# A vision tower layer on 8 cores: the calls of all four compute engines in another order, and twelve net of its rounding, back and dequantizing steps moved from GpSimd to VectorE

## The chip, the cores and the metric

The kernel runs on 8 cores of one Trainium2 chip, each core on 8 of the 64 images, with no traffic between cores. The metric is the device time of the slowest core in microseconds (us), the median of several executions. Engines are named as the profile names them: PE (TensorE), DVE (VectorE), ACT (ScalarE), POOL (GpSimd), SP (SyncE, which here only issues DMAs).

## The reference, cut to what matters

```
h = patches(x) @ W.T + b ; class token in front ; + pos_enc    # 64 images x 37 tokens x 256
a = layernorm(h) ; xt = layernorm(a)*ln_w + ln_b ; prev = xt one token back
K, V = mix(xt, prev, mk) @ Wk, mix(xt, prev, mv) @ Wv ; R = sigmoid(mix(xt, prev, mr) @ Wr)
S[t] = S[t-1]*decay + K[t]
h = h + a + (R * (S*first + K)*V) @ Wo
f = layernorm(h)
hid = silu(q(f) @ q(w_gate).T) * (q(f) @ q(w_up).T)            # inner width 704
out = h + f + q(hid) @ q(w_down).T
```

`q` is a blockwise rounding to the eight FP4 magnitudes: each 16 neighbours of the last axis share a scale (largest magnitude / 6), are divided by it, rounded to the grid, and multiplied by it again. Weights and activations both go through it.

## The kernel before, in words

A core has 296 tokens in three tiles of 111, 111 and 74 (3, 3 and 2 images). The mixing part works on two groups: group 0 is tile 0 (111 tokens), group 1 is tiles 1 and 2 (185).

`q` runs on 18 units of data. Units 0 to 3 are the gate and up weights (`gu_nat`, 128 x 768 three times, and 128 x 512 for unit 3), units 4 and 5 the down weights (`dn_nat`, 128 x 704), units 6 to 8 the three token tiles (`u2`, up to 111 x 256), units 9 to 17 the hidden activations `hid`, three pieces (256, 256 and 192 wide) of each tile. Unit u goes through a fixed chain of calls, each of which waits on the semaphore `s_q[u]` that the one ahead of it raises:

- `block_max`, `block_scale`, `block_inverse`, `scaled` on DVE (the largest of each block into PSUM, the scale into SBUF, its inverse into PSUM, and the data times the inverse);
- `magnitude` on ACT (the absolute value times 2^22 as bf16 into `q_abs`);
- `magic` on DVE (a maximum on the bf16 tile);
- the rounding step `round_by_m` (data + `q_abs`), the back step `back_by_m` (`q_abs` - data) and the dequantizing step `dequant` (times the scale). These three are written once as helpers (L317, L323, L329) and called on DVE or on POOL, unit by unit. Their operands all lie in SBUF. Units 6, 7 and 17 have fused rounding and back steps, which only DVE runs.

After its dequantizing step a unit is transposed on PE (`turn_weights`, `turn_down`, `turn_x`, `turn_h`), ACT copies the result out of PSUM, and for the gate and up weights and the tokens a second part with the remainder follows (`leave_rest`, `weights_rest`, `leave_x_rest`, `x_rest`). `gate_up(j, p)` are the fp32r matmuls of tile j and piece p, `gate` the silu on ACT, `hidden` the product on DVE, `down(j, p)` the last matmuls, `result(j)` the sum on DVE ahead of the store.

The mixing part ahead of that: `embed(j)` on PE, statistics on DVE (`embed_stats`, `embed_mean`, `embed_variances`), four small POOL operations (`ln1_small`), `norm` on ACT, `turn_z` on PE, `affine` and `own_part` on ACT, `mix(g, m)` on DVE (xt of the previous token times 1-m, added to the own part), `project(g, kind)` on PE, then on DVE `scan`, `sum_and_key`, `times_value`, `times_receptance`, on PE `mix_out(j)`, and again statistics (`mixing_*`, with `ln3_small` on POOL). R needs no `mix`: its weights are scaled by `scale_weights` on ACT.

Each engine runs its calls in the order in which they stand in its block; nothing is reordered. Semaphores tie the engines, and PSUM banks are handed round by two fixed tables (`A_ORDER` on banks 5 to 7 for the mixing part, `B_ORDER` on banks 0 to 3 for the rest): a job takes its bank when the job ahead of it in that bank has been read out. So `mix_out(1)` for instance needs the bank that `keep_residual(0)` releases. The DMAs are all issued by SP at the start, in one order.

Of the kernel before, what the change touches and what calls it, by code (L numbers as in the profile page):

```python
# [142 lines left out]
def build(nc, patches, w_embed, vectors, w_mix, pos_enc, pos_add, w_gate_up, w_down, out):  # L143
# [3 lines left out]
    with ctx:  # L147
# [185 lines left out]
        def _(pool):  # L333
# [55 lines left out]
            constants()  # L389
            positions()  # L390
            back_by_m(0)
            dequant(0)
            ln1_small(0)
            round_by_m(1)
            ln1_small(1)
            dequant(1)
            ln1_small(2)
            round_by_m(2)
            back_by_m(2)
            dequant(2)  # L400
            round_by_m(5)
            round_by_m(3)
            dequant(5)
            dequant(3)
            ln3_small(0)
            round_by_m(4)
            back_by_m(4)
            ln3_small(1)
            dequant(4)
            ln3_small(2)  # L410
            dequant(7)
            round_by_m(8)
            back_by_m(8)
            dequant(8)
            back_by_m(9)
            dequant(9)
            round_by_m(11)
            round_by_m(10)
            back_by_m(11)
            dequant(11)  # L420
# [5 lines left out]
            round_by_m(14)  # L426
            back_by_m(14)
            dequant(14)
            dequant(13)
            round_by_m(15)  # L430
            round_by_m(16)
            dequant(15)
            dequant(16)
# [3 lines left out]
        def _(act):  # L437
# [162 lines left out]
            load_vectors()  # L600
            negative_identity()
            decay_tables()
            first_factors()
            magnitude(0)
            magnitude(1)
            norm(0)
            weights_out(0, 0)
            weights_out(0, 1)
            residual(0)
            scale_weights(2)  # L610
            magnitude(2)
            norm(1)
            affine(0)
            residual(1)
            own_part(0, 0)
            norm(2)
            residual(2)
            own_part(0, 1)
            receptance(0)
            affine(1)  # L620
            affine(2)
            magnitude(5)
            magnitude(3)
            own_part(1, 0)
            magnitude(4)
            own_part(1, 1)
            receptance(1)
            weights_out(1, 0)
            silu_table()
            weights_rest(0, 1)  # L630
            weights_rest(1, 0)
            weights_rest(0, 0)
            weights_out(1, 1)
# [4 lines left out]
            weights_rest(1, 1)  # L638
            magnitude(6)
            weights_rest(2, 0)  # L640
            weights_out(3, 0)
            weights_rest(2, 1)
            weights_out(3, 1)
            x_norm(1)
            weights_rest(3, 0)
            x_out(0)
            keep_residual(1)
            weights_rest(3, 1)
            x_rest(0)
            magnitude(7)  # L650
            x_norm(2)
            down_out(1)
            down_out(3)
            gate(0, 0)
            keep_residual(2)
            magnitude(8)
            gate(0, 1)
            x_out(1)
            gate(0, 2)
            x_rest(1)  # L660
            magnitude(9)
            down_out(2)
            down_out(0)
            gate(1, 0)
            x_out(2)
            magnitude(11)
            magnitude(10)
            gate(1, 1)
            h_out(0, 0)
            x_rest(2)  # L670
            magnitude(12)
            gate(1, 2)
            gate(2, 0)
            h_out(0, 2)
# [4 lines left out]
            h_out(0, 1)  # L679
            h_out(1, 0)  # L680
# [7 lines left out]
            h_out(2, 2)  # L688

        @block.vector  # L690
        def _(dve):
# [178 lines left out]
            others()  # L870
# [3 lines left out]
            round_by_m(0)  # L874
            block_max(1)
            embed_stats(0)
            block_scale(1)
            embed_mean(0)
            block_inverse(1)
            embed_variances(0)  # L880
            scaled(1)
            block_max(2)
            block_max(3)
            magic(1)
            embed_stats(1)
            block_scale(2)
            block_inverse(2)
            embed_mean(1)
            block_scale(3)
            scaled(2)  # L890
            embed_variances(1)
            block_inverse(3)
            back_by_m(1)
            embed_stats(2)
            embed_mean(2)
            block_max(4)
            embed_variances(2)
            block_scale(4)
            magic(2)
            block_inverse(4)  # L900
            block_max(5)
            scaled(4)
            block_scale(5)
            mix(0, 0)
            block_inverse(5)
            mix(0, 1)
            scaled(5)
            scan(0)
            scaled(3)
            magic(5)  # L910
            sum_and_key(0)
            magic(3)
            times_value(0)
            times_receptance(0)
            mix(1, 0)
            back_by_m(5)
            mix(1, 1)
            back_by_m(3)
            mixing_stats(0)
            scan(1)  # L920
# [5 lines left out]
            times_receptance(1)  # L926
            block_max(6)
# [3 lines left out]
            mixing_stats(1)  # L931
            mixing_mean(1)
            mixing_variance(1)
            round_fused(6)
            back_fused(6)
            dequant(6)
            mixing_stats(2)
            block_max(7)
            mixing_mean(2)
            block_scale(7)  # L940
            mixing_variance(2)
            block_inverse(7)
            scaled(7)
            round_fused(7)
            block_max(8)
            back_fused(7)
            block_scale(8)
            block_inverse(8)
            hidden(0, 0)
            scaled(8)  # L950
            block_max(9)
            block_scale(9)
            magic(8)
            block_inverse(9)
            hidden(0, 1)
            scaled(9)
            block_max(10)
            hidden(0, 2)
            block_scale(10)
            magic(9)  # L960
            block_max(11)
            block_inverse(10)
            block_scale(11)
            round_by_m(9)
            block_inverse(11)
            scaled(11)
            scaled(10)
            hidden(1, 0)
            magic(11)
            block_max(12)  # L970
            magic(10)
            block_scale(12)
            block_inverse(12)
            hidden(1, 1)
            scaled(12)
            block_max(13)
            back_by_m(10)
            magic(12)
            hidden(1, 2)
            block_scale(13)  # L980
            block_max(14)
            block_inverse(13)
            block_scale(14)
# [3 lines left out]
            scaled(14)  # L987
            magic(13)
            block_max(15)
            hidden(2, 1)  # L990
            block_scale(15)
            magic(14)
            block_max(16)
            back_by_m(13)
            block_scale(16)
            block_inverse(15)
            block_inverse(16)
            scaled(15)
            scaled(16)
            magic(15)  # L1000
            hidden(2, 2)
            magic(16)
            block_max(17)
            result(0)
            back_by_m(15)
            back_by_m(16)
            block_scale(17)
            block_inverse(17)
            scaled(17)
            round_fused(17)  # L1010
            back_fused(17)
# [4 lines left out]
        def _(pe):  # L1016
# [192 lines left out]
            embed(0)  # L1209
            embed(1)  # L1210
            turn_weights(0)
            embed(2)
            turn_z(0)
            leave_rest(0, 0)
            leave_rest(0, 1)
            keep_busy(5, "wt", 1, 0)
            turn_weights(1)
            project(0, 'r')
            turn_z(1)
            turn_z(2)  # L1220
            project(0, 'k')
            project(0, 'v')
            project(1, 'r')
            mix_out(0)
            project(1, 'k')
            leave_rest(1, 0)
            project(1, 'v')
            turn_weights(2)
            leave_rest(1, 1)
            mix_out(1)  # L1230
            leave_rest(2, 0)
            turn_weights(3)
# [7 lines left out]
            turn_down(1)  # L1240
            turn_down(3)
            gate_up(0, 0)
            gate_up(0, 1)
            turn_x(1)
# [80 lines left out]
```

## Time and profile before

| | |
|---|---|
| median of 3 runs | 79.75 us (79.42 to 80.1) |
| the profiled execution | 79.76 us |
| its span on the slowest core (core 6) | 77.7 us |
| spans of the 8 cores | 76.2 to 77.7 us |
| PE busy | 62.9 us (81%) |
| DVE busy | 59.0 us (76%) |
| POOL busy | 45.8 us (59%) |
| ACT busy | 44.0 us (57%) |

The span runs from the first to the last instruction of a core; the 2.1 us between it and the time of the execution lie around it. Busy means that an instruction of the engine is recorded as running; an instruction that is held up after its start counts as busy too.

### The profile page before, as it was taken

The page shows a single profiled execution, that of the slowest core. Times are in us where ns is not written, and L with a number is a line of the kernel's source. Part 1 is how long each engine was busy: PE and PEld are TensorE (multiplying, and loading weights), DVE is VectorE, ACT ScalarE, POOL GpSimd, SP SyncE. Part 2 cuts the span into 40 slices and gives each one's busy share as a digit, 9 for nine tenths or more (in the row PEclk, how much of TensorE's full clock was granted, in tenths as well). Part 3 has the DMA queues.
Part 4 walks back from the last instruction along what each step waited for, and adds up shares of the span by engine and source line. Part 5 has one row for each costly group of instructions (what it writes and reads, how often), then busy time and mean ns, then how long its engine had stood idle before and what let it go on. Part 6 is the DMA issues. An engine that isn't in the chain of part 4 may idle for free. (4 is left out here: it accounts for less than half of the span.)

```text
span 77.7 us, 1174 instructions; the slowest of 8 cores (76.2 to 77.7 us)
## 1 busy us (share of the span) xinstructions
PE 62.9 (81%) x332; PEld 50.4 (65%) x332; DVE 59.0 (76%) x158; ACT 44.0 (57%) x128; POOL 45.8 (59%) x82
## 2 busy tenths in 40 slices
PE   0990399999994925899987399799999999999930
PEld 0980377788693914898887297678878578555510
DVE  0085604199999999999999979679999999996020
ACT  4999000019969690485992897996865654333200
POOL 6100049562899998076358699922858998984000
PEclk9999999999999999759999999999999999999996
DMA  0969999998100000000000000000000000020201
GB/s 11 292 153 245 273 318 326 361 315 297 75 0 0 13 0 0 0 8 0 0 0 0 0 0 0 0 0 8 0 0 0 0 0 0 0 59 0 59 0 39
DMA packets 2405, 5.54 MB, mean 71 GB/s; under 512 B 440, under 2 KB 1120, under 8 KB 2272
## 3 DMA queue, kind: packets, MB, share of 16 engines
q1 hardware_dynamic: 2256, 5.47, 23.8%
q8 instruction: 2, 0.03, 0.2%
q10 hardware_dynamic: 144, 0.01, 0.1%
q14 instruction: 3, 0.02, 0.1%
HBM read 5.18 MB, written 0.30 MB: 71 GB/s over the span
## 5 line engine op out<-in xcount | busy, mean ns | idle before, releaser
L1045 PE MATMUL bank<-w_t,patch_t 128*111 128x256 f32 (+1 forms) x36 | 11.0, 468 | 3.2 <-DMA patch_t<-in_patches 3.2
L1138 PE MATMUL bank<-gu_t,x_dqt 128*111 128x512 f32 (+3 forms) x54 | 12.8, 383 | 0.0
L1045 PEld LDWEIGHTS bank<-w_t,patch_t 128*111 128x111 f32 (+1 forms) x36 | 7.5, 212 | 5.9 <-DMA patch_t<-in_patches 3.5
L1138 PEld LDWEIGHTS bank<-gu_t,x_dqt 128*111 128x111 f32 (+1 forms) x54 | 8.4, 164 | 2.3
L1168 PE MATMUL bank<-dn_t,h_dqt 128*111 128x256 f32 (+3 forms) x36 | 9.1, 386 | 0.0
L707 DVE TENSOR_REDUCE bank<-gu_nat 128x48 f32<-128x768 f32 (+1 forms) x4 | 3.5, 890 | 7.0 <-DMA gu_nat<-in_w_gate_up 7.0
L529 ACT ACTIVATE q_abs<-gu_nat 128x768 bf16<-128x768 f32 (+1 forms) x4 | 3.2, 794 | 9.8 <-DVE gu_nat L726 9.8
L1084 PE MATMUL bank<-mixed,att_t 128*128 128x111 f32 (+1 forms) x32 | 5.6, 323 | 3.0 <-DVE mixed L793 2.0
L734 DVE TENSOR_SCALAR q_abs<-q_abs 111x256 bf16<-111x256 bf16 (+5 forms) x15 | 6.9, 459 | 1.2 <-ACT q_abs L529 0.9
L1030 PE MATMUL bank<-ident 128*128 128x128 f32 x30 | 5.7, 360 | 2.0 <-POOL cst L344 2.0
L1084 PEld LDWEIGHTS bank<-mixed,att_t 128*128 128x128 f32 x32 | 4.9, 205 | 3.4 <-issue 3.3
L793 DVE SCALAR_TENSOR_TENSOR mixed<-xt,one_minus,mixed 128x108 f32<-128x108 f32 (+1 forms) x8 | 6.7, 882 | 0.0
L1168 PEld LDWEIGHTS bank<-dn_t,h_dqt 128*111 128x111 f32 (+3 forms) x36 | 5.3, 164 | 2.1 <-issue 1.1
L1030 PEld LDWEIGHTS bank<-ident 128*128 128x128 f32 x30 | 5.2, 266 | 2.0 <-POOL cst L344 2.0
L329 POOL TENSOR_TENSOR hid<-hid,q_scale 111x256 f32<-111x256 f32 (+3 forms) x9 | 5.5, 620 | 1.7 <-DVE hid L753 1.0
L329 POOL TENSOR_TENSOR gu_nat<-gu_nat,q_scale 128x768 f32<-128x768 f32 (+1 forms) x4 | 5.5, 1385 | 1.0 <-DVE gu_nat L323 0.9
L356 POOL TENSOR_TENSOR pos<-pos,pos_b 128x256 f32<-128x256 f32 x1 | 0.7, 722 | 8.5 <-DMA pos_b<-in_pos_add 8.5
L529 ACT ACTIVATE q_abs<-hid 111x256 bf16<-111x256 f32 (+3 forms) x9 | 3.5, 398 | 3.8 <-DVE hid L726 3.8
L720 DVE RECIPROCAL bank<-q_scale 111x16 f32<-111x16 f32 (+6 forms) x18 | 5.4, 306 | 0.2
L317 POOL TENSOR_TENSOR gu_nat<-gu_nat,q_abs 128x768 f32<-128x768 f32 (+1 forms) x3 | 4.4, 1480 | 1.8 <-DVE q_abs L734 1.8
L317 POOL TENSOR_TENSOR dn_nat<-dn_nat,q_abs 128x704 f32<-128x704 f32 x2 | 3.3, 1638 | 3.3 <-DVE q_abs L734 3.3
L317 POOL TENSOR_TENSOR hid<-hid,q_abs 111x256 f32<-111x256 f32 (+2 forms) x7 | 4.8, 696 | 0.5 <-DVE q_abs L734 0.2
(107 smaller groups left out, 160.4 us busy)
## 6 DMA issues: line engine op xcount, KB each, us to landing
gu_nat<-in_w_gate_up SPq DMA_DIRECT2D x3, 384.0 KB, 8.4
att_t<-in_w_mix SPq DMA_DIRECT2D x1, 1024.0 KB, 11.6
w_t<-in_w_embed SPq DMA_DIRECT2D x2, 384.0 KB, 6.8
dn_nat<-in_w_down SPq DMA_DIRECT2D x1, 704.0 KB, 12.6
patch_t<-in_patches SPq DMA_DIRECT2D x2, 333.0 KB, 7.9
gu_nat<-in_w_gate_up SPq DMA_DIRECT2D x1, 256.0 KB, 9.2
patch_t<-in_patches SPq DMA_DIRECT2D x1, 222.0 KB, 8.5
out<-res SPq DMA_DIRECT2D x2, 96.0 KB
```

What stands on the lines that cost most here:

```text
L317: engine.tensor_tensor(v, v, q_abs[u][0:n, :], ALU.add).then_inc(s_q[u], 1)
L329: engine.tensor_tensor(blocks(v), blocks(v), q_scale[u][0:n, :].unsqueeze(2).broadcast_to([n, nb, BLK]), ALU.mult).then_inc(s_q[u], 1)
L529: nc.scalar.activation(q_abs[u][0:n, :], value[u], ACT.Abs, scale=MAGIC).then_inc(s_q[u], 1)
L707: nc.vector.tensor_reduce(q_max[u][0:n, :], blocks(value[u]), AX.X, ALU.max, apply_absolute_value=True).then_inc(s_q[u], 1)
L720: nc.vector.reciprocal(q_inv[u][0:n, :], q_scale[u][0:n, :]).then_inc(s_q[u], 1)
L734: nc.vector.tensor_scalar(q_abs[u][0:n, :], q_abs[u][0:n, :], 1.5 * MAGIC, None, ALU.max).then_inc(s_q[u], 1)
L793: nc.vector.scalar_tensor_tensor(own, prev, one_minus[:, m, k:k + 1], own, ALU.mult, ALU.add).then_inc(s_mixed, 1)
L1030: nc.tensor.matmul(banks[bank][:, 0:P], ident[:, :], ident[:, :], start=True, stop=True)
L1045: nc.tensor.matmul(ps[0:n, 0:C], patch_t[:, at:at + n], w_t[:, c, :], start=(c == 0), stop=False)
L1084: last = nc.tensor.matmul(ps[:, d * w:(d + 1) * w], att_t[:, m, k, d * P:(d + 1) * P], mixed[:, m, k, lo:hi], start=(k == 0), stop=(k == K ...
L1138: last = nc.tensor.matmul(ps[0:n, 0:2 * cn], x_dqt[a][:, j, k, 0:n], gu_t[w][:, k, 2 * c0:2 * (c0 + cn)], start=(k == a == w == 0), stop=( ...
L1168: last = nc.tensor.matmul(ps[0:n, 0:C], h_dqt[0:rows, j, c, 0:n], dn_t[0:rows, c, :], start=(c == 0), stop=(c == IC - 1))
```

## The change

Every engine's list of calls is written in another order; SP's is untouched, and so are `A_ORDER`, `B_ORDER`, all helpers and every semaphore value. Of the rounding, back and dequantizing steps 16 go from POOL to DVE: back 0, rounding 2, rounding 4, rounding 5, dequantizing 4, dequantizing 5, rounding 8, back 8, back 9, rounding 11, dequantizing 11, rounding 14, dequantizing 14, dequantizing 13, rounding 16 and dequantizing 16. Four go from DVE to POOL: back 3, back 5, back 10 and back 13. On POOL 26 such steps are left of 38. The rest of the diff is order; two lines of it stand for the many:

```
@@ block.vector
             round_by_m(0)
+            back_by_m(0)
+            others()
...
+            mix(0, 0)
+            embed_stats(2)
+            magic(2)
...
+            round_by_m(2)
```

On PE, the place between the projection of R and that of V for group 0 (`own_w`, `prev_w`: projection of R; `z`: `turn_z`; `mixed,att_t`: projections of K and V, 4 rows each; `ident,gu_nat`: `turn_weights(1)`). Before:

```order
L1180 MATMUL bank<-ident,gu_nat 128x128 x6
L1072 MATMUL bank<-xt,own_w 128x111
L1074 MATMUL bank<-xt,prev_w 128x3x36 x2
L1076 MATMUL bank<-xt,own_w 128x111
L1072 MATMUL bank<-xt,own_w 128x111
L1074 MATMUL bank<-xt,prev_w 128x3x36 x2
L1076 MATMUL bank<-xt,own_w 128x111
L1056 MATMUL bank<-ident,z 128x111 x2
L1056 MATMUL bank<-ident,z 128x74 x2
L1084 MATMUL bank<-mixed,att_t 128x111 x8
```

After, on the same engine at the same place:

```order
L1072 MATMUL bank<-xt,own_w 128x111
L1074 MATMUL bank<-xt,prev_w 128x3x36 x2
L1076 MATMUL bank<-xt,own_w 128x111
L1072 MATMUL bank<-xt,own_w 128x111
L1074 MATMUL bank<-xt,prev_w 128x3x36 x2
L1076 MATMUL bank<-xt,own_w 128x111
L1056 MATMUL bank<-ident,z 128x74 x2
L1056 MATMUL bank<-ident,z 128x111 x2
L1084 MATMUL bank<-mixed,att_t 128x111 x4
L1180 MATMUL bank<-ident,gu_nat 128x128 x6
L1084 MATMUL bank<-mixed,att_t 128x111 x4
```

The transposes of weight unit 1 have moved from ahead of all three projections to between K and V.

On DVE, from the last statistics of the embedding on to the first mix (`var`: variances; `dn_nat`: the down weights; `mixed`: `mix`). Before:

```order
L769 BN_STATS stats<-bank 74x6
L774 MEMSET mark 128x1
L775 BN_AGGR mv<-stats 74x2
L707 TENSOR_REDUCE bank<-dn_nat 128x44
L782 SCALAR_TENSOR_TENSOR var<-cst,mv 74x2
L714 TENSOR_SCALAR q_scale<-bank 128x44
L734 TENSOR_SCALAR q_abs<-q_abs 128x768
L720 RECIPROCAL bank<-q_scale 128x44
L707 TENSOR_REDUCE bank<-dn_nat 128x44
L726 SCALAR_TENSOR_TENSOR dn_nat<-dn_nat,bank 128x704
L714 TENSOR_SCALAR q_scale<-bank 128x44
L793 SCALAR_TENSOR_TENSOR mixed<-xt,one_minus,mixed 128x3x36 x2
```

After, on DVE (all line numbers of this file are 12 lower from here on; L317 is the rounding step):

```order
L714 SCALAR_TENSOR_TENSOR gu_nat<-gu_nat,bank 128x768
L323 TENSOR_TENSOR gu_nat<-q_abs,gu_nat 128x768
L781 SCALAR_TENSOR_TENSOR mixed<-xt,one_minus,mixed 128x3x36 x2
L757 BN_STATS stats<-bank 74x6
L722 TENSOR_SCALAR q_abs<-q_abs 128x768
L762 MEMSET mark 128x1
L763 BN_AGGR mv<-stats 74x2
L702 TENSOR_SCALAR q_scale<-bank 128x32
L770 SCALAR_TENSOR_TENSOR var<-cst,mv 74x2
L317 TENSOR_TENSOR gu_nat<-gu_nat,q_abs 128x768
L695 TENSOR_REDUCE bank<-dn_nat 128x44
L781 SCALAR_TENSOR_TENSOR mixed<-xt,one_minus,mixed 128x3x36 x2
```

The first mix now stands ahead of the statistics of the last tile and of all work on the down weights, and the rounding of unit 2 has come to DVE, ahead of the second mix.

On DVE, where tile 0's token unit is finished (`u`), the down weights now follow on the same engine:

```order
L741 SCALAR_TENSOR_TENSOR u<-q_abs,u 111x256
L329 TENSOR_TENSOR u<-u,q_scale 111x256
L317 TENSOR_TENSOR dn_nat<-dn_nat,q_abs 128x704
L329 TENSOR_TENSOR dn_nat<-dn_nat,q_scale 128x704
L695 TENSOR_REDUCE bank<-u 111x16
L826 BN_STATS stats<-bank 74x6
```

Before, the same engine had there:

```order
L753 SCALAR_TENSOR_TENSOR u<-q_abs,u 111x256
L329 TENSOR_TENSOR u<-u,q_scale 111x256
L838 BN_STATS stats<-bank 74x6
L707 TENSOR_REDUCE bank<-u 111x16
```

Two 704-wide steps have come in ahead of the next tile's quantization.

## Rows read from the trace of the kernel before

**Rows 1.** The page, part 1: busy time of each engine, share, instructions.
```profile
PE 62.9 (81%) x332; PEld 50.4 (65%) x332; DVE 59.0 (76%) x158; ACT 44.0 (57%) x128; POOL 45.8 (59%) x82
```

**Rows 2.** The page, part 4: the chain that ended last, by engine.
```profile
DVE 18%; PE 13%; POOL 7%; ACT 3%; issue 2%; DVEq 0%
```

**Rows 3.** Timeline of DVE and POOL, 23 to 30 us (start, duration, engine, line, operation).
```profile
23.38 1.20 DVE L782 SCALAR_TENSOR_TENSOR var<-cst,mv 74x2 f32<-74x2 f32 x1
...
26.01 1.64 POOL L317 TENSOR_TENSOR gu_nat<-gu_nat,q_abs 128x768 f32<-128x768 f32 x1
...
26.86 0.92 DVE L793 SCALAR_TENSOR_TENSOR mixed<-xt,one_minus,mixed 128x108 f32<-128x108 f32 x1
...
27.70 1.80 DVE L793 SCALAR_TENSOR_TENSOR mixed<-xt,one_minus,mixed 128x108 f32<-128x108 f32 x1
27.73 1.65 POOL L323 TENSOR_TENSOR gu_nat<-q_abs,gu_nat 128x768 f32<-128x768 bf16 x1
```

**Rows 4.** The page, part 5: groups by line; count, then busy us and mean ns.
```profile
L734 DVE TENSOR_SCALAR q_abs<-q_abs 111x256 bf16<-111x256 bf16 (+5 forms) x15 | 6.9, 459 | 1.2 <-ACT q_abs L529 0.9
...
L793 DVE SCALAR_TENSOR_TENSOR mixed<-xt,one_minus,mixed 128x108 f32<-128x108 f32 (+1 forms) x8 | 6.7, 882 | 0.0
```

**Rows 5.** The instructions of line L793: duration ns min/median/max, first and last start us.
```profile
L793 DVE SCALAR_TENSOR_TENSOR mixed<-xt,one_minus,mixed x8: 317/656/1799, 26.9 to 38.4; 128x108 f32<-128x108 f32 x4, 128x180 f32<-128x180 f32 x4
```

**Rows 6.** Timeline of DVE, single rows between 18 and 70 us.
```profile
18.56 0.35 DVE L734 TENSOR_SCALAR q_abs<-q_abs 128x768 bf16<-128x768 bf16 x1
...
35.55 1.15 DVE L831 SCALAR_TENSOR_TENSOR rkv<-r_sb,skv_sb 128x222 f32<-128x222 f32 x1
...
46.36 0.87 DVE L747 SCALAR_TENSOR_TENSOR u<-q_abs,u 111x256 f32<-111x256 bf16 x1
...
63.32 0.22 DVE L734 TENSOR_SCALAR q_abs<-q_abs 111x256 bf16<-111x256 bf16 x1
...
68.23 1.21 DVE L323 TENSOR_TENSOR hid<-q_abs,hid 74x256 f32<-74x256 bf16 x2
```

**Rows 7.** Windows: stretch and length, then busy us of PE, PEld, DVE, ACT, POOL.
```profile
15.17:71.41 56.24, 49.75 (x287) 40.56 (x286) 53.27 (x148) 36.86 (x115) 40.06 (x56) 0.97 0.09 29
```

**Rows 8.** Groups by form: the rounding and back steps on either engine, mean ns.
```profile
L317 POOL TENSOR_TENSOR gu_nat<-gu_nat,q_abs 128x768 f32<-128x768 f32 x2 | 3.3, 1642 | 1.5 <-DVE q_abs L734 1.5
...
L323 POOL TENSOR_TENSOR dn_nat<-q_abs,dn_nat 128x704 f32<-128x704 bf16 x1 | 1.5, 1536 | 0.1
...
L323 POOL TENSOR_TENSOR hid<-q_abs,hid 111x256 f32<-111x256 bf16 x2 | 1.4, 684 | 1.0 <-DVE hid L317 1.0
```

**Rows 9.** The same view, DVE.
```profile
L323 DVE TENSOR_TENSOR gu_nat<-q_abs,gu_nat 128x768 f32<-128x768 bf16 x1 | 0.9, 941 | 0.0
...
L323 DVE TENSOR_TENSOR dn_nat<-q_abs,dn_nat 128x704 f32<-128x704 bf16 x1 | 0.9, 880 | 0.0
...
L323 DVE TENSOR_TENSOR hid<-q_abs,hid 111x256 f32<-111x256 bf16 x2 | 0.8, 410 | 0.0
```

**Rows 10.** Timeline of PE; in brackets the idle time before a row and its releaser.
```profile
29.61 1.11 PE L1084 MATMUL bank<-mixed,att_t 128*128 128x111 f32 x8 [1.99 <-DVE mixed L793]
...
44.03 1.10 PE L1095 MATMUL bank<-att_t,rkv 128*111 128x256 f32 x4 [1.70 <-DVE rkv L831]
...
50.38 3.05 PE L1138 MATMUL bank<-gu_t,x_dqt 128*111 128x512 f32 x12
...
72.51 2.04 PE L1168 MATMUL bank<-dn_t,h_dqt 128*74 128x256 f32 x8
```

**Rows 11.** Timeline: mixing inputs on ACT, and the last steps of units 17 and tile 2.
```profile
24.58 0.67 ACT L499 ACTIVATE mixed<-xt,vec 128x111 f32<-128x111 f32 x2
...
71.06 0.35 DVE L753 SCALAR_TENSOR_TENSOR hid<-q_abs,hid 74x192 f32<-74x192 bf16 x1
...
71.49 0.51 POOL L329 TENSOR_TENSOR hid<-hid,q_scale 74x192 f32<-74x192 f32 x1 [0.99 <-DVE hid L753]
...
74.66 0.42 DVE L865 TENSOR_TENSOR res<-bank,h 74x256 f32<-74x256 f32 x1 [2.73 <-PE bank L1168]
```

More of the change, by code:

```diff
@@ L621, in _ @@
             affine(2)
-            magnitude(5)
[L623 to L633, printed above, removed]
+            own_part(1, 0)
+            own_part(1, 1)
+            magnitude(3)
+            magnitude(4)
+            weights_rest(0, 0)
+            weights_rest(0, 1)
+            weights_out(1, 0)
+            weights_out(1, 1)
+            receptance(1)
+            silu_table()
+            weights_rest(1, 0)
+            magnitude(5)
+            weights_rest(1, 1)
             x_norm(0)
@@ L660, in _ @@
             x_rest(1)
+            magnitude(8)
+            down_out(2)
+            magnitude(10)
             magnitude(9)
[L662 removed]
+            gate(1, 0)
+            magnitude(11)
+            x_out(2)
+            gate(1, 1)
             down_out(0)
[L664 to L668, printed above, removed]
+            x_rest(2)
+            gate(1, 2)
+            magnitude(12)
             h_out(0, 0)
[L670 to L672 removed]
             gate(2, 0)
[L674 removed]
             magnitude(13)
@@ L688, in _ @@
             h_out(2, 2)
+            keep_residual(2)
         @block.vector
@@ L931, in _ @@
             mixing_stats(1)
+            magic(5)
             mixing_mean(1)
+            round_fused(6)
             mixing_variance(1)
-            round_fused(6)
             back_fused(6)
             dequant(6)
+            round_by_m(5)
+            dequant(4)
+            block_max(7)
             mixing_stats(2)
-            block_max(7)
+            block_scale(7)
+            block_inverse(7)
             mixing_mean(2)
-            block_scale(7)
+            scaled(7)
+            dequant(5)
@@ L941, in _ @@
             mixing_variance(2)
-            block_inverse(7)
-            scaled(7)
             round_fused(7)
+            hidden(0, 0)
+            back_fused(7)
+            block_max(9)
+            hidden(0, 1)
+            block_scale(9)
+            block_max(10)
             block_max(8)
-            back_fused(7)
+            block_scale(10)
+            block_inverse(9)
             block_scale(8)
+            block_inverse(10)
             block_inverse(8)
-            hidden(0, 0)
+            scaled(10)
@@ L950, in _ @@
             scaled(8)
-            block_max(9)
-            block_scale(9)
+            hidden(0, 2)
+            scaled(9)
+            block_max(11)
             magic(8)
[L954 to L959, printed above, removed]
+            block_scale(11)
+            round_by_m(8)
+            block_inverse(11)
+            back_by_m(8)
             magic(9)
-            block_max(11)
-            block_inverse(10)
@@ L963, in _ @@
-            block_scale(11)
+            magic(10)
+            scaled(11)
+            hidden(1, 0)
+            block_max(12)
             round_by_m(9)
[L965 to L968, printed above, removed]
             magic(11)
-            block_max(12)
-            magic(10)
+            back_by_m(9)
+            round_by_m(11)
             block_scale(12)
+            hidden(1, 1)
             block_inverse(12)
-            hidden(1, 1)
+            block_max(13)
@@ L975, in _ @@
             scaled(12)
-            block_max(13)
-            back_by_m(10)
-            magic(12)
[L979 to L983, printed above, removed]
+            block_scale(13)
+            hidden(1, 2)
+            block_inverse(13)
+            block_max(14)
+            block_scale(14)
+            magic(12)
+            dequant(11)
             scaled(13)
@@ L1209, in _ @@
             embed(0)
+            turn_weights(0)
             embed(1)
-            turn_weights(0)
+            turn_z(0)
             embed(2)
-            turn_z(0)
             leave_rest(0, 0)
```

178 lines of the change are left out of this document (81 added, 97 removed).

## The prediction

> **What bounds the kernel now.** I read the page's busy shares first: PE leads with 62.9 us, DVE has 59.0, POOL 45.8 [rows 1]. Shares alone would point at PE. The chain of waits says otherwise: it ends on PE, but over its length DVE holds 18% of the span against PE's 13%, with POOL at 7% [rows 2]. Next I looked at who waits for whom in the middle: PE stands 1.99 us for `mix` and 1.70 us for `times_receptance`, both DVE [rows 10]. So DVE feeds PE.
>
> Then I asked what DVE does with its time. From 15.17 us (the first tile's statistics, before which it waits for DMA) to 71.41 us (the back step of unit 17) are 56.24 us, and DVE is recorded busy for 53.27 of them [rows 7]. But some of that is no work. A `mix` row of 108 columns takes 0.92 us while POOL rounds unit 2, and the next one 1.80 us while POOL does the back step of the same unit [rows 3]; the shortest row of that line takes 0.32 [rows 5]. The rows end when POOL's ends or shortly before. Held-up rows are those whose two inputs both lie in SBUF, and the bf16 maxima of `magic`; rows with one input in PSUM (`scaled`, `hidden`) are not held up. POOL and DVE take turns on something.
>
> The stretch summed over the trace:
> - `magic` (L734): 15 rows take 6.9 us [rows 4]. Free ones take 0.35 us at 768 columns and 0.22 at 256 [rows 6], so 15 free ones are 3 x 0.35 + 3 x 0.32 + 9 x 0.22 = 4.0. Held up: 2.9.
> - `mix` (L793): 8 rows take 6.7 us [rows 4]; free, at 0.32 [rows 5] to 0.36 each, 2.7. Held up: 4.0.
> - the variance of tile 2, 1.20 for 0.16: 1.0 [rows 3]. `times_receptance(0)`, 1.15 for 0.37: 0.8. The fused rounding of unit 6, 0.87 for 0.43: 0.4. The last two back steps, 1.21 for 0.76: 0.5 [rows 6].
>
> That is 9.6 us of hold-up. With 56.24 - 53.27 = 3.0 us idle, DVE loses 12.6 us of the 56.24 and works 43.6. The whole question is how these three numbers change; I call the 12.6 the lost time.
>
> **What the change adds to DVE.** Prices are DVE's own rows less the 0.08 us by which successive rows overlap: 0.94 - 0.08 = 0.86 at 768 columns, 0.88 - 0.08 = 0.80 at 704, 0.41 - 0.08 = 0.33 at 256 [rows 9], and by interpolation 0.27 at 192 and 0.6 at 512. Back 0 (0.9) falls into the time when DVE waits for the DMA of unit 1: nothing on the path. Behind 15.17 us come rounding 2 (0.86), four 704-wide steps (3.2), six 256-wide (2.0) and four 192-wide (1.1): 7.2. Gone are back 3 (0.6), back 5 (0.8), backs 10 and 13 (0.66): 2.1. Net +5.1 us of work; 43.6 becomes 48.7.
>
> **What it takes off POOL** is 16 steps against 4, at 1.64, 1.54 and 0.68 us for the three widths [rows 8]: about 11 us. POOL is not the bound, so that is worth nothing by itself, only through the turns.
>
> **What the new order does to the lost time.** I followed the new lists call by call with the durations of the trace. The places that matter:
> - The first weights. Dequantizing 0 is free of the wait for `positions` and ends near 11.6 us, so `turn_weights(0)` and then `turn_z(0)` run ahead of `embed(2)`. `own_part(0, 0)` ended at 25.25 [rows 11]; now its input is there after `turn_z(0)`, near 19, and it ends at about 20.3. `scale_weights` has gone behind it and still ends near 23.3 (four ACT rows, 0.4 us apart), ahead of the bank that the projection of R needs (`residual(1)`, about 24.2).
> - `mix(0, 0)` stands right behind back 1 and runs at 21.9 to 22.6 with POOL idle: 0.7 us in place of 2.6, and 6.9 us earlier than the 29.50 at which the row of [rows 3] ended. PE's projection of K then waits only for its bank, near 26.9 in place of 29.61 [rows 10].
> - Rounding 2 on DVE runs near 23.7 while POOL's small operations wait. `mix(0, 1)` follows at 25.3, just as those end.
> - `mix(1, 0)`, `mix(1, 1)` and `times_receptance(0)` fall behind dequantizing 2 and ahead of rounding 3, where POOL has nothing: near 30.2 to 32.1 (before, 36.70).
> - `times_receptance(1)` ends near 37.8 (before, 43.96), `mix_out(1)` needs `keep_residual(0)` as well, near 38.3, and starts 5.7 us earlier than 44.03 [rows 10]. `gate_up(0, 0)` starts near 43.9 in place of 50.38 [rows 10].
> - From there DVE has its 704-wide steps (rounding 5, dequantizings 4 and 5, 2.4 us) ahead of tile 1's tokens: the lead of 6.5 us shrinks. `hidden(0, 1)` ends near 48.5 (before, 54.41), and behind it the moved token steps cost net 2.5 us at 0.33 and 0.27 each, less some hold-ups.
>
> Lost time in this walk: about 1.0 in gaps between dependent rows, 0.9 behind POOL's small power operations, 0.7 for PE between projection and `mix_out`, 0.9 in turns among the token units: 3.5 us. A walk finds no surprises, and three places are close races: `mix(0, 1)` against dequantizing 1 (1.45 us if POOL is first), `times_receptance(0)` against rounding 3 (1.1), dequantizing 4 against back 5 (0.8). I add a quarter of these 3.35: 0.9. Lost time 4.4.
>
> **The sum.** Back 17 ends at 15.17 + 48.7 + 4.4 = 68.3 us in place of 71.41, so 3.1 us earlier. Behind it the path is as before: dequantizing 17 on POOL to 72.00 [rows 11], the transpose, the copies, and PE's last eight rows, 2.04 us [rows 10], then the result at 74.66 [rows 11] and the store. Is PE in time for that? From 50.38 to the end of its last row, 74.55, it was busy nearly throughout [rows 10]: 24.2 us. It now starts near 43.9 + 0.9 and has 0.6 us of `turn_down` behind that point which stood ahead of it: 44.8 + 24.8 = 69.6, ahead of 74.55 - 3.1 = 71.4. So DVE sets the end, by less than 2 us. The profiled execution, 79.76 us, is 0.01 from the median; 79.76 - 3.1 = **76.7 us**.
>
> **The page's rules.** The trace shows `mix` recorded at 27.70, 0.03 us ahead of POOL's back step at 27.73, and held up all the same until that was nearly over [rows 3]. The Trainium skill (SBUF — State Buffer, "Who interferes with whom") says that VectorE in a two-port mode or with two SBUF inputs and GpSimd exclude each other for the whole instruction, and that the first to issue wins. The trace agrees on the exclusion and its size, not plainly on who wins: a record's start is not the moment at which the turn is taken. By that rule taken at the records, `mix(0, 1)` and the two other races go to DVE and the sum would be 0.9 us lower, 75.8.
>
> **Rivals.**
> 1. *The races go to POOL* (all three): the lost time is 3.5 + 3.35 = 6.85, the sum 15.17 + 48.7 + 6.85 = 70.7, and the time 79.1 us. For it: the row at 27.70. Against: in two of the three DVE's call is ready without a wait while POOL's has just been released.
> 2. *The turns stay what they are* (slower). The change hands DVE 5.1 us of work and the hold-ups fall only with the number of POOL steps, 9.6 x 26/38 = 6.6, while the idle 3.0 us stay. Lost time 9.6, end of back 17 at 73.5, 2.1 us late: 81.8 us. It decides from a lost time of 12.6 - 5.1 = 7.5 on. Its place is the token stage, where DVE was busy with hardly a gap already and gets a net eight more steps. For it: DVE has more rows of the kind that can be held up. Against: the long POOL steps (1.5 us) are those that fell on `mix`, and they are the ones that the order separates. The Trainium skill (Perfetto Trace Analysis, "Optimizing Scalar/DVE Operations") says the same in general: moving work between GpSimd and VectorE might not help, as they share a port.
> 3. *PE or ACT becomes the bound.* PE's sum above, 69.6, would have to grow by 2; a lower granted clock behind an idle stretch of 1 to 2 us, as before the projections, could do it. It takes away 1 us: 77.7 us.
> 4. *The walk comes out, and the token stage loses nothing*: lost time 2.5, 74.8 us.
>
> **How the numbers follow.** Forecast (76.2 to 77.3) 0.30, rival 3 0.12, the walk without races and rival 4 together 0.22, rival 1 and what lies between it and the forecast 0.23, rival 2 0.13. A measurement can tell about 1% here. Faster by over 1% is below 78.95: the first three, and of rival 1's stretch three fifths: 0.78. Within 1%: 0.11. Slower by over 1%: 0.11. The range runs from rival 4 to just above rival 1: 74.6 to 79.3.
>
> **What would show it.** Right: `mix` (L781) at 8 rows near 3 us in all; the projection of K for group 0 starting near 27 us; `gate_up(0, 0)` near 44 to 45; DVE's hold-ups and idle time together between 3.5 and 5.5 us from its first statistics to back 17; the end still on DVE and POOL. Wrong: `mix(0, 0)` not ready before 25 us because `turn_z(0)` waits; `magic` and the 704-wide steps at 1.2 us and more each in the token stage; or PE's `gate_up` rows with long idle times in front of them, released by ACT's copies, which I took to fit in.

## The result, and the profile after

| | before | after |
|---|---|---|
| median, us (lowest to highest) | 79.66 (79.42 to 80.1), 4 runs | 75.72 (75.1 to 76.62), 4 runs |
| profiled execution, us | 79.76 | 75.1 |
| span of the slowest core, us | 77.7 | 73.3 |

The ratio is 0.9478, 95% interval 0.9431 to 0.9526: 3.9 us off the median, where 3.1 were forecast. Medians, here and below, are of all executions, while the ratios leave out those in a slower state that some executions fall into; after, that is the one of 76.62 us, without which the median is 75.52 and the gain 4.1 us. The profiled execution lost 4.7.

All rows of after are those of core 1, span 73.0 us, the one that its page shows; core 0, with 73.3 us, has an episode of low clock that is taken up below. The page, part 1, answers to [rows 1], and part 4, the chain that ended last by engine, to [rows 2]:

```profile
PE 61.3 (84%) x332; PEld 48.6 (67%) x332; DVE 55.7 (76%) x170; ACT 44.3 (61%) x128; POOL 37.4 (51%) x70
...
PE 51%; DVE 17%; DMA 10%; ACT 8%; POOL 4%; issue 4%; SPq 1%; DVEq 0%
```

DVE has twelve more instructions and is recorded busy 3.3 us less. That alone says that much of what stood in the trace as DVE's work was waiting. The chain is now PE's for half the span. The two shares of PE, 13% and 51%, don't compare as they stand, since the chain of before is followed back only to 42.61 us; from that distance to the first statistics on (41.84 us after), PE holds 9.8 us of it before and 21.3 after, DVE 13.7 and 2.1. The same stretch as in [rows 7], from the first statistics to the end of back 17, and the two parts of it on either side of the start of `gate_up(0, 0)` (columns as there):

```profile
14.40:65.66 51.26, 47.87 (x286) 38.75 (x284) 48.26 (x158) 36.95 (x114) 33.33 (x45) 1.00 0.11 37
```

```profile
43.45:65.66 22.21, 21.50 (x112) 15.89 (x112) 21.36 (x85) 12.51 (x41) 12.26 (x19) 1.00 0.02 6
```

It lasts 51.26 us and not 56.24. DVE is busy for 48.26 us, against the 48.7 priced as pure work, and idle for 3.0, as before. So hardly any hold-up is left. The shares by part, before and after: to `gate_up(0, 0)` 35.21 and 29.05 us, behind it 21.03 and 22.21.

The groups that carried the hold-up, against [rows 4] and [rows 5]: `magic` from the page, part 5, then the instructions of the `mix` line (ns min/median/max).

```profile
L722 DVE TENSOR_SCALAR q_abs<-q_abs 111x256 bf16<-111x256 bf16 (+5 forms) x15 | 3.9, 271 | 1.0 <-ACT q_abs L517 0.9
```

```profile
L781 DVE SCALAR_TENSOR_TENSOR mixed<-xt,one_minus,mixed x8: 317/363/406, 21.0 to 30.6; 128x108 f32<-128x108 f32 x4, 128x180 f32<-128x180 f32 x4
```

`mix` went from 6.7 us to 2.5, `magic` from 6.9 to 3.9. Timeline of DVE, POOL and PE, 21 to 32 us, against [rows 3] and [rows 10]:

```profile
21.02 0.57 DVE L781 SCALAR_TENSOR_TENSOR mixed<-xt,one_minus,mixed 128x108 f32<-128x108 f32 x2
...
22.67 0.95 DVE L317 TENSOR_TENSOR gu_nat<-gu_nat,q_abs 128x768 f32<-128x768 f32 x1
22.82 1.34 POOL L335 TENSOR_TENSOR ln<-var,cst 74x2 f32<-74x2 f32 x1
...
24.33 0.56 DVE L781 SCALAR_TENSOR_TENSOR mixed<-xt,one_minus,mixed 128x108 f32<-128x108 f32 x2
24.39 0.55 POOL L335 TENSOR_TENSOR ln<-ln,cst 74x1 f32<-74x1 f32 x1
...
24.90 1.49 POOL L329 TENSOR_TENSOR gu_nat<-gu_nat,q_scale 128x768 f32<-128x768 f32 x1
...
26.31 1.11 PE L1084 MATMUL bank<-mixed,att_t 128*128 128x111 f32 x8 [0.22 <-ACT r_sb L495]
...
29.61 1.36 DVE L781 SCALAR_TENSOR_TENSOR mixed<-xt,one_minus,mixed 128x180 f32<-128x180 f32 x4
...
30.88 0.28 DVE L722 TENSOR_SCALAR q_abs<-q_abs 128x512 bf16<-128x512 bf16 x1
31.08 0.38 DVE L819 SCALAR_TENSOR_TENSOR rkv<-r_sb,skv_sb 128x222 f32<-128x222 f32 x1
```

The walk holds to within about 1 us down to here. The second pair of `mix` rows and POOL's dequantizing 1 are the first of the three races: DVE is in front by 0.57 us. `times_receptance(0)` (`rkv`, 0.38 us) and dequantizing 4 (below, 0.88) are free as well.

The start of the gate and up matmuls, 40 to 44 us, on DVE, POOL, ACT and PE:

```profile
40.82 0.88 DVE L317 TENSOR_TENSOR dn_nat<-dn_nat,q_abs 128x704 f32<-128x704 f32 x1
40.94 1.61 POOL L335 TENSOR_TENSOR ln<-ln 111x1 f32<-111x1 f32 x1
41.62 0.88 DVE L329 TENSOR_TENSOR dn_nat<-dn_nat,q_scale 128x704 f32<-128x704 f32 x1
42.51 1.52 POOL L323 TENSOR_TENSOR dn_nat<-q_abs,dn_nat 128x704 f32<-128x704 bf16 x1
42.59 0.57 ACT L503 ACTIVATE u<-bank,ln 111x256 f32<-111x256 f32 x1 [0.75 <-POOL ln L335]
...
43.45 3.04 PE L1138 MATMUL bank<-gu_t,x_dqt 128*111 128x512 f32 x12 [1.07 <-ACT x_dqt L533]
```

Here the hold-up runs the other way: POOL's operation on one column waits behind rounding 5 and then dequantizing 4, 1.61 us (in `down45`, an experiment below, the same operation takes 0.19), and the normalization of tile 1 on ACT stands idle for it.

The end of the program, on DVE, POOL and PE, against [rows 11]:

```profile
65.31 0.35 DVE L741 SCALAR_TENSOR_TENSOR hid<-q_abs,hid 74x192 f32<-74x192 bf16 x1
65.73 0.51 POOL L329 TENSOR_TENSOR hid<-hid,q_scale 74x192 f32<-74x192 f32 x1 [1.71 <-DVE hid L741]
66.05 1.03 PE L1168 MATMUL bank<-dn_t,h_dqt 128*74 128x256 f32 x4
67.05 2.04 PE L1168 MATMUL bank<-dn_t,h_dqt 128*74 128x256 f32 x8
69.20 0.42 DVE L853 TENSOR_TENSOR res<-bank,h 74x256 f32<-74x256 f32 x1 [2.73 <-PE bank L1168]
```

PE goes from one group of rows straight into its last eight, with no wait for unit 17. In the chain it is released by POOL for the last time at 54.81 us and then works to 69.09 with hardly a gap. From `gate_up(0, 0)` to its last row it takes 25.6 us (before, 24.2).

### The profile page after: what moved, and what is told of

It reads as the page before. It is cut to its first block, busy times and chain, and to the rows that moved or that the text cites. A ratio compares the mean times of both kernels' runs of the same rounds, so it can differ in the third digit from the quotient of the medians.

```text
span 73.0 us, 1174 instructions; the slowest of 8 cores (71.9 to 73.3 us)
## 1 busy us (share of the span) xinstructions
PE 61.3 (84%) x332; PEld 48.6 (67%) x332; DVE 55.7 (76%) x170; ACT 44.3 (61%) x128; POOL 37.4 (51%) x70
## 4 chain that ended last, share of the span: by engine, by line
PE 51%; DVE 17%; DMA 10%; ACT 8%; POOL 4%; issue 4%; SPq 1%; DVEq 0%
PE bank L1138 14%; PE bank L1168 11%; DMA patch_t<-in_patches 10%; PE bank L1045 7%; PE bank L1084 4%; POOL ln L335 3%; PE bank L1074 3%; PE bank L1150 3%; DVE gu_nat L714 2%; DVE bank L695 2%; PE bank L1072 2%; PE bank L1076 1%; DVE q_abs L722 1%; ACT own_w L477 1%; ACT q_abs L517 1%
## 5 line engine op out<-in xcount | busy, mean ns | idle before, releaser
L561 ACT ACTIVATE gu_t<-bank 128x128 fp32r<-128x128 f32 (+3 forms) x18 | 3.9, 325 | 3.6 <-PE bank L1180 3.6
L1084 PE MATMUL bank<-mixed,att_t 128*128 128x111 f32 (+1 forms) x32 | 5.0, 300 | 0.2 <-ACT r_sb L495 0.2
L329 POOL TENSOR_TENSOR hid<-hid,q_scale 111x256 f32<-111x256 f32 (+2 forms) x5 | 3.0, 608 | 4.0 <-DVE hid L323 2.1
L335 POOL TENSOR_TENSOR ln<-mv,cst 111x1 f32<-111x1 f32 (+1 forms) x6 | 2.2, 366 | 5.6 <-DVE mv L763 4.7
L542 ACT ACTIVATE silu<-bank 111x256 f32<-111x256 f32 (+3 forms) x9 | 3.3, 363 | 2.7 <-PE bank L1138 2.7
L722 DVE TENSOR_SCALAR q_abs<-q_abs 111x256 bf16<-111x256 bf16 (+5 forms) x15 | 3.9, 271 | 1.0 <-ACT q_abs L517 0.9
L569 ACT ACTIVATE gu_t<-bank 128x128 fp32r<-128x128 f32 (+3 forms) x18 | 4.2, 304 | 0.6 <-PE bank L1192 0.6
L551 ACT ACTIVATE h_dqt<-bank 128x222 f32<-128x222 f32 (+3 forms) x9 | 2.5, 304 | 3.0 <-PE bank L1150 2.8
```

Of the source, the lines that this page charges most:

```text
L329: engine.tensor_tensor(blocks(v), blocks(v), q_scale[u][0:n, :].unsqueeze(2).broadcast_to([n, nb, BLK]), ALU.mult).then_inc(s_q[u], 1)
L335: nc.gpsimd.tensor_tensor(out, in0, in1, op).then_inc(step, 1)
L569: ins = nc.scalar.activation(gu_t[1][:, k, dst:dst + w], banks[bank][:, src:src + w], ACT.Copy)
L722: nc.vector.tensor_scalar(q_abs[u][0:n, :], q_abs[u][0:n, :], 1.5 * MAGIC, None, ALU.max).then_inc(s_q[u], 1)
L1084: last = nc.tensor.matmul(ps[:, d * w:(d + 1) * w], att_t[:, m, k, d * P:(d + 1) * P], mixed[:, m, k, lo:hi], start=(k == 0), stop=(k == K ...
```

## The experiments

"Path" is the time from the first statistics to the start of the last `result`. It is free of the start, which lies between 13.4 and 15.2 us from core to core in the two profiled executions. After, it is 54.80 us (54.69 to 54.85 on seven cores, and 56.22 on core 0, with the low clock). Before, it is 59.49 us on three cores, core 6 among them, and 59.69 to 60.50 on the other five. Where nothing else is said, the path of a run is that of its cores without such a loss.

The kernel before has a low clock too, on all eight cores: behind PE's wait of 1.9 to 2.0 us for `mix` [rows 10], the granted clock over the next 4 us is 0.57 to 0.79. Core 6, columns as in [rows 7]:

```profile
29.61:33.61 4.00, 3.30 (x19) 3.15 (x20) 4.00 (x8) 1.15 (x2) 1.40 (x2) 0.79 0.00 0
```

On the three cores with 59.49 us it is 0.70, 0.77 and 0.79, and their paths agree all the same, so there it costs nothing; the five others have 0.57 to 0.67. After, PE waits there for 0.2 us, and all eight cores have 1.00. Each ratio is to the kernel before on the same chip (79.68 to 80.1 us). Edits are against the changed kernel where nothing else is said.

**Order and engines apart.** `assign` has the order of the change and the engines of before; where its POOL steps stand among the others was my choice. `engines` is the reverse.

```diff
# assign, block.gpsimd (and so for all twenty steps)
             dequant(1)
+            round_by_m(2)
             back_by_m(2)
...
# engines, against before, block.vector
             magic(2)
+            round_by_m(2)
```

> The changed order, but every rounding, back and dequantizing step on the engine of before (16 back on GpSimd, 4 back on VectorE). If the order alone makes the gain (theory C), 75.5 to 76.5 us. If the moved steps are needed, since GpSimd takes 1.6 us for each large one and stands in VectorE's way with each (theory A), the steps of units 2, 4 and 5 come late and hold-ups return: 77.3 to 79.5 us.

> The order of before, with each rounding, back and dequantizing step on the engine of the change, behind the magic or inverse call that feeds it. Theory A (order and engine only work together): VectorE has 5 us more to do and mix still meets GpSimd's operations on units 1 and 2; no gain, 79.0 to 82.0 us. Rival (fewer GpSimd steps are what helps): 76.0 to 78.0 us.

Measured: `assign` 82.65 us, ratio 1.0292 (1.0252 to 1.0332), path 61.3. `engines` 84.53 us, ratio 1.0499 (1.0374 to 1.0624), path 62.5. (For `engines` the ratio rests on a median of 83.7 us.) Both came out slower than theory A had them, whose ranges ended at 79.5 and 82.0. Each half makes the kernel slower, by 1.8 and 3.0 us on the path; together they take 4.7 off. The two lose in different places. `assign` is still ahead at `gate_up(0, 0)`, 32.6 us behind the first statistics (before, 35.2), and loses behind it, where PE needs 28.6 us to its last row and not 24.2: it stands 1.5 us for dequantizing 5 and several times for POOL's steps on `hid`. `engines` is behind already, at 36.6 us, and needs 25.8 from there. With the order alone `mix` is back at 6.7 us; with the engines alone it is 5.4 and `magic` 6.0, and DVE is busy for 63.2 us.

**First part and last part apart.** `head` is the change up to the second piece of `gate_up`, with the calls of before for units 8 to 17 behind it; `tail` is the reverse.

```diff
# head, block.gpsimd, behind the statistics of tile 2
+            round_by_m(8)
+            back_by_m(8)
...
+            back_by_m(9)
+            round_by_m(11)
```

> The changed order and assignments up to the second gate_up job (units 0 to 7, the mixing part, hidden(0, 0)), and behind that the lists of before, steps on the engines of before. If the gain comes from the mixing part and the weights (theory A, the turns of VectorE and GpSimd taken apart there), this keeps all or nearly all of it: 75.0 to 76.3 us. If the moved token steps carry a good part (rival B), it stays near 77.5 or above.

> The reverse: the lists of before up to the second gate_up job, and the changed order and assignments of units 8 to 17 behind it. Theory A: no gain or a small loss, 79.2 to 80.8 us. Rival B: 77.5 us or less.

Measured: `head` 77.54 us, 0.9658 (0.9622 to 0.9694), path 55.44, and 57.0 on two cores; `tail` 80.47 us, 1.0052 (1.002 to 1.0084), path 60.29. By its time `head` missed: 77.54 us is where the rival had it, and 2.6 us off the median are well short of "all or nearly all". By the path theory A holds: it gains 4.05 of the 4.7 us by the first part, and in the profiled execution the two cores with 57.0 us, which have the low clock, are the two that end last (see below). The new token stage costs 0.8 us on the old first part and saves 0.64 on the new one: with tokens coming earlier it has something to do.

**What a turn costs, and which POOL work takes one.** Both kernels put one more POOL instruction, on tiles that nothing else uses, behind dequantizing 2, where the `mix` rows of group 1 stand (their output is not changed by it). It reads SBUF in `port_tt` and only writes in `port_ms`, at about the same length.

```diff
             dequant(2)
+            extra()
# port_tt
+  nc.gpsimd.tensor_tensor(spare_a[:, :], spare_a[:, :], spare_b[:, :], ALU.add)
# port_ms, spare_a of 1920 columns
+  nc.gpsimd.memset(spare_a[:, :], 0.0)
```

> The changed kernel with one more GpSimd operation: an addition of two spare SBUF tiles, 768 columns, behind dequantizing 2, where GpSimd is idle for 1.7 us and VectorE runs the four mix rows of group 1. Nobody waits for it. If an operation of GpSimd holds up VectorE rows with two SBUF inputs (theory A), the four mix rows take 2.4 to 2.9 us in place of 1.35 and the end comes 0.9 to 1.4 us later. If the long rows of before came from something else, they stay at 1.35 and the end stays.

> As the kernel with the extra addition, but the extra GpSimd operation is a memset of 1920 columns at the same place: it writes SBUF and reads none. If VectorE's rows with two SBUF inputs are held up by GpSimd's reading, the four mix rows stay at 1.35 us. If any GpSimd operation does it, they take 2.4 us or more, as with the addition (2.9).

Timeline of POOL and DVE around it in `port_tt` (core 1), the first three of the four `mix` rows (all four take 2.89 us), then in `port_ms` (core 1):

```profile
29.66 1.82 POOL L387 TENSOR_TENSOR spare_a<-spare_a,spare_b 128x768 f32<-128x768 f32 x1
29.74 2.57 DVE L791 SCALAR_TENSOR_TENSOR mixed<-xt,one_minus,mixed 128x180 f32<-128x180 f32 x3
```

```profile
29.98 1.70 POOL L387 MEMSET spare_a<- 128x1920 f32 x1
30.09 1.36 DVE L791 SCALAR_TENSOR_TENSOR mixed<-xt,one_minus,mixed 128x180 f32<-128x180 f32 x4
31.36 0.46 DVE L732 TENSOR_SCALAR q_abs<-q_abs 128x512 bf16<-128x512 bf16 x1
```

The operation that reads holds the first row up for 1.94 us, until it is over: the path is 55.95 us, 1.15 longer, for one step of 1.8 us. The memset leaves all four two-input rows at 1.36 us, to the hundredth what they take without it, and lengthens only the bf16 maximum, from 0.28 to 0.46; the path stays at 54.80. The single executions, 76.64 and 75.22 us, lie the same way; they are one each and on different chips, and the argument rests on the paths. The Trainium skill (SBUF — State Buffer, "Who interferes with whom") says that two inputs in SBUF contend with GpSimd work that reads SBUF and not with work that only writes it, and that a two-port mode of VectorE contends with GpSimd. These two traces agree with the first two cases; the bf16 maximum, lengthened beside the write, fits the third if it ran in a two-port mode, which no row shows.

**Which of the moved steps count.** `r2pool` gives rounding 2 alone back to POOL, `down45` roundings and dequantizings 4 and 5.

```diff
# r2pool, block.gpsimd, and out of block.vector
             dequant(1)
+            round_by_m(2)
             back_by_m(2)
# down45, block.gpsimd, and out of block.vector
             ln3_small(0)
+            round_by_m(4)
             back_by_m(4)
             ln3_small(1)
+            round_by_m(5)
+            dequant(4)
             back_by_m(5)
             ln3_small(2)
+            dequant(5)
```

> The changed kernel with one step, rounding 2, back on GpSimd behind dequantizing 1; all else as changed. In the run with all steps back, the second mix row pair of group 0 stood 4.8 us behind three GpSimd operations in a row. If that one place makes the loss (theory A), times_receptance(0) comes 3.0 to 3.6 us later and the kernel takes 78.0 to 79.3 us. If it is the number of steps on GpSimd that counts (rival), one step costs about its own difference of 0.7 us: 76.1 to 76.7 us.

> The changed kernel with four steps back on GpSimd: roundings 4 and 5 and dequantizings 4 and 5 (the 704-wide ones), rounding 2 staying on VectorE. The prediction let these four shrink the lead by 2.4 us of VectorE's time. Theory A: GpSimd takes 1.5 us for each, its small operations of ln3_small wait in its own queue behind them, and turn_down waits for dequantizing 5: later by 1.5 to 4 us, 77.2 to 79.7 us. Rival (VectorE's time is what is short in this stage): the kernel gets faster, 74.0 to 75.2 us.

Measured: `r2pool` 78.91 us, 0.9871 (0.9819 to 0.9922), path 57.9: one step of the twenty is worth 3.1 us of the 4.7. Timeline of POOL and DVE in `r2pool` (core 3), 24 to 29 us:

```profile
24.10 1.49 POOL L329 TENSOR_TENSOR gu_nat<-gu_nat,q_scale 128x768 f32<-128x768 f32 x1
24.23 3.10 DVE L782 SCALAR_TENSOR_TENSOR mixed<-xt,one_minus,mixed 128x108 f32<-128x108 f32 x1 [0.45 <-ACT mixed L488]
25.55 1.64 POOL L317 TENSOR_TENSOR gu_nat<-gu_nat,q_abs 128x768 f32<-128x768 f32 x1
27.25 1.81 DVE L782 SCALAR_TENSOR_TENSOR mixed<-xt,one_minus,mixed 128x108 f32<-128x108 f32 x1
27.27 1.65 POOL L323 TENSOR_TENSOR gu_nat<-q_abs,gu_nat 128x768 f32<-128x768 bf16 x1
```

Without rounding 2 on DVE ahead of it, POOL's small operations are not held up, dequantizing 1 starts 9.5 us behind the first statistics and not 10.5, and with rounding 2 in its own queue POOL goes from one long step into the next. A `mix` row of 0.3 us waits through two of them, the second row through the third: 4.8 us for the pair in place of 0.56. All eight `mix` rows are back at 6.8 us, and `times_receptance(0)` comes 3.5 us later than in the change. `assign` has the same five rows: on core 3, 0.07 us earlier and of the same lengths to within 0.02 us.

`down45` 77.73 us, 0.9745 (0.9703 to 0.9788), path 56.9 (58.0 on four cores): four steps worth 2.1 us. `gate_up(0, 0)` starts 0.2 us earlier than in the change, and PE then waits for the down weights (core 3, PE at `turn_down(3)` and `turn_down(1)`):

```profile
49.12 0.82 PE L1204 MATMUL bank<-ident,dn_nat 128*64 128x128 f32 x6 [2.19 <-issue]
```

Dequantizing 5 had ended on POOL at 49.02.

**A better version.** `less` takes the 1.61 us wait at 40.94 for its lead: the statistics of tile 2 and the scale of unit 7 go ahead of dequantizings 4 and 5. `better` and `better2` move more of the token calls forward, on ACT too; in both dequantizing 5 goes behind `hidden(0, 0)`, in `better` also behind unit 7's last rounding and back steps and the first steps of unit 8.

```diff
# less, block.vector
             round_by_m(5)
-            dequant(4)
-            block_max(7)
             mixing_stats(2)
+            mixing_mean(2)
+            mixing_variance(2)
+            block_max(7)
             block_scale(7)
             block_inverse(7)
-            mixing_mean(2)
             scaled(7)
+            dequant(4)
             dequant(5)
-            mixing_variance(2)
```

> The changed kernel with the waits that its trace shows around 41 to 50 us taken out: the statistics of tile 2 and ln3_small(2) ahead of the down weights' steps, dequantizing 4 behind scaled(7), so that VectorE does not run two such steps in a row while GpSimd's last small operation of ln3_small(1) waits (1.6 us for 0.2), x_norm(2) and unit 8 ahead of hidden(0, 1). gate_up(0, 0) should start 0.5 to 0.7 us earlier. If VectorE's order there sets the end, 74.2 to 75.3 us; if the matmuls behind it do, or the holes only move, 75.4 to 76.2 us.

> As the last, and besides x_norm(2) and unit 8's steps ahead, with back 5 left ahead of ln3_small(2) on GpSimd, since in the first attempt PE stood 3.3 us for dequantizing 5 in front of turn_down. If both the token units and the down weights come in time: 74.3 to 75.4 us. If the holes only move again: 75.6 to 77 us.

> The changed kernel with one small piece of VectorE's order altered: behind rounding 5 come the statistics of tile 2, then block_max(7) to scaled(7), and only then dequantizing 4 and 5. GpSimd's small operation of ln3_small(1), which waited 1.4 us behind rounding 5 and dequantizing 4, should wait 0.7, and x_norm(1) come 0.7 us earlier. If that wait set the end: 74.7 to 75.4 us. If dequantizing 5 or the matmuls behind it do: 75.5 to 76.3 us.

Measured: `better` 79.48 us, 0.9972 (0.9929 to 1.0015), a miss by 3 us and more. `gate_up(0, 0)` starts 0.6 us earlier, and PE then stands 3.3 us for dequantizing 5, which ends at 48.58 (core 5, PE):

```profile
48.68 0.82 PE L1204 MATMUL bank<-ident,dn_nat 128*64 128x128 f32 x6 [3.32 <-issue]
```

Behind the pause the granted clock over the next 4 us is 0.50 to 0.68 on all eight cores. PE needs 30.1 to 30.9 us from `gate_up(0, 0)` to its last row and not 25.6, so that the path is 58.6 to 59.4 us.

`better2` 75.64 us, 0.9436 (0.9362 to 0.9509), path 55.07: no better than the change, since PE gains 0.6 us ahead of `gate_up(0, 0)` and loses 1.0 behind it, 0.72 of it again for dequantizing 5. The holes only moved. `less` 75.11 us, 0.9421 (0.9354 to 0.9487), path 54.15, 0.65 shorter than the change. Timeline of `less` (core 2), 41 to 46 us, on DVE, POOL and PE:

```profile
41.14 0.88 DVE L317 TENSOR_TENSOR dn_nat<-dn_nat,q_abs 128x704 f32<-128x704 f32 x1
41.26 0.81 POOL L335 TENSOR_TENSOR ln<-ln 111x1 f32<-111x1 f32 x1
...
43.15 3.04 PE L1138 MATMUL bank<-gu_t,x_dqt 128*111 128x512 f32 x12 [0.45 <-ACT x_dqt L533]
...
43.73 2.37 POOL L335 TENSOR_TENSOR ln<-ln,cst 74x1 f32<-74x1 f32 x1
44.01 1.69 DVE L329 TENSOR_TENSOR dn_nat<-dn_nat,q_scale 128x704 f32<-128x704 f32 x2
```

POOL's small operation waits for one DVE step and not two; ACT comes 0.8 us sooner and PE 0.6. The wait has moved to an operation of tile 2, and does no harm there: that tile's normalization starts 32.0 us behind the first statistics, and 32.7 in the change. The intervals of `less` and of the change overlap; the path is what tells them apart.

## Why the prediction was right, and where it missed

- **The time: inside the range, below the forecast.** 75.72 us lies between 74.6 and 79.3, but not in the stretch of 76.2 to 77.3 with the largest chance; it lies where the walk without races and rival 4 stood, at 0.22. The number is also nearer than the sum deserves. The path lost 4.7 us and not 3.1, and what was given back of that goes, as far as the traces show, to a low clock (below), for which the sum had no term; rival 3 named it.
- **What bounds the kernel: right before, not all the way after.** That DVE's time held about 9.6 us of waiting for POOL is shown from two sides: DVE's busy time in the stretch fell from 53.27 to 48.26 us while 5.1 us of work were added, and one POOL operation put among the `mix` rows makes the path 1.15 us longer where a write of the same length does nothing.
- **The work on DVE: right.** 48.7 us priced, 48.26 recorded, so it was priced too high by 0.4 us or a little more.
- **The walk: right ahead of the token stage.** Projection of K at 26.31 (forecast 26.9), `gate_up(0, 0)` at 43.45 (43.9), both on a core that starts 0.8 us earlier; from the first statistics on they are 11.9 and 29.05 us, forecast 11.7 and 29.6 with the quarter races in.
- **The lost time: the term that was mis-sized.** 4.4 us were forecast, and the stretch shows 51.26 - 48.7 = 2.6, below the 3.5 to 5.5 named as the sign. Of the 1.8 us between, a good 0.5 lie ahead of `gate_up(0, 0)`: all three races go to DVE, so the 0.9 us put in for them are not there. (POOL's 1.61 us wait at 40.94, which the walk does not have, stands against it.) The other 1.3 lie behind it: 23.5 us forecast, 22.21 measured. The turns among token units, entered at 0.9, are not to be seen: `magic` takes 3.9 us in all, where free rows were priced at 4.0.
- **The end: the step that failed.** "The end still on DVE and POOL" does not hold. With the lost time gone on DVE, back 17 came 5.0 us earlier by its path, and PE, which was to be ready 1.8 us ahead of DVE, became the engine that goes through. PE's own sum was good: its last row was forecast 54.4 us behind the first statistics and ended at 54.7. It is DVE that came in under it. From back 17 to the last result are 3.54 us (before, 3.25): of the 5.0 us 4.7 arrive. Rival 4's DVE is thus nearly what happened on an undisturbed core, and rival 3's bound took the next 0.3. One of the signs of being wrong was there as well: `gate_up(0, 0)` stood 1.07 us, released by ACT's copy, where it had not stood before. The copy itself was late through POOL, held up by DVE's two steps.
- **From 4.7 to 4.1 us, and 3.9 with all executions.** Rival 3 also named a lower clock behind an idle stretch. The profiled execution has it on core 0. There PE stood for 1.06 us ahead of `gate_up(0, 0)`, and over the 4 us behind it the granted clock is 0.57, so most of them pass at the lower of its two levels, 1.2 GHz and not 2.4:

```profile
43.04:47.04 4.00, 4.00 (x11) 2.90 (x12) 3.49 (x13) 1.35 (x5) 2.75 (x5) 0.57 0.00 0
```

The same 12 rows take 4.59 us there and 3.04 on core 1, and the path is 56.22 us and not 54.80. Where such a core is also a late starter, it sets the time. In `head` two cores have it: their path is 2.5 us shorter than that of before, the others' 4.05, and the median fell by 2.56. In each of the four executions of after the core that ends last has a mean granted clock of 0.952 to 0.954; in the profiled one that is core 0, the others having 0.972 to 0.999. That points to the same loss in the three that have no trace, but where in them the clock fell, and that this makes up all of the difference, was not shown. Nor is it the same 4.7 us that the profiled execution lost: its slowest core has a path only 3.3 us shorter than core 6 before, and started 1.1 us earlier. That the two figures agree is chance.
- **Rival 2, the turns stay what they are** (81.8 us), is what `engines` shows in kind: it keeps the order, moves the work, and loses. **Rival 1** did not happen. The lost race for `mix(0, 1)` was put at 1.45 us; in `r2pool`, where POOL has three steps in a row and not one, losing it costs 3.5 on the way to `times_receptance(0)`. In the change itself POOL would have had two, dequantizing 1 and back 2, so the price was probably low there too; no run shows it.

Open: who gets the turn. Before, a `mix` row recorded 0.03 us ahead of POOL lost it [rows 3], and so did one recorded 0.02 us ahead in `r2pool`. In both cases POOL's step followed its own last one with under 0.1 us between; at 40.94 DVE's two steps keep POOL's waiting operation out in the same way. An engine with its next instruction ready seems to keep the turn against one that waits, but no run was made that varies this gap alone.

## What to carry to other kernels

Where two engines shut each other out, their recorded busy time is not work: take the shortest row of each form as its price, and call the rest lost time. Here moving steps between the two paid only with an order that keeps the long steps of one away from the rows of the other: either half alone cost 3 to 5%, and both together gave 5%. Look first for two or three long steps queued without a gap, since a short row that meets them waits for more than one, and expect the next engine in line to take over the end once the lost time is gone.

## What the runs showed that was not expected

- PE's pause ahead of `gate_up(0, 0)` and the clock behind it: in `after`, `head`, `port_tt`, `port_ms` and `r2pool` it is 1.0 to 1.1 us long on each of 40 cores, and on 5 of them the clock over the next 4 us is 0.57 and the 12 rows take 4.6 us. In those of the kernel before, `tail`, `assign`, `engines`, `down45`, `less`, `better` and `better2`, with a pause of 0.45 us or none recorded there, all 64 cores have 1.00. The length of a pause does not decide alone: behind 1.5 us in `assign`, ahead of `turn_down(3)`, all eight cores keep 1.00, and behind 2.2 us there in `down45` four of eight do.
- One rounding step, 0.95 us long on DVE and 1.64 on POOL, is worth 3.1 us of the path, by what it lets POOL queue in a row.
